# Settling in pipelined groups, residual sums made in the output projection, the last convolution tap on ScalarE

**Trace summary.** The page is one execution under the profiler, slowest core; times in us unless marked ns, Lnnn a source line. Parts: engine busy times, 40 slices in busy tenths (PEclk is TensorE's granted clock), DMA queues, the critical chain, the costliest instruction groups (busy, mean ns, idle before and its releaser), DMA issues. The chain is left out here.

```text
span 3368.3 us, 55601 instructions
## 1 busy us (share of the span) xinstructions
PE 2838.2 (84%) x20256; PEld 2085.0 (62%) x20256; DVE 1912.1 (57%) x3932; ACT 1480.3 (44%) x2587; POOL 1682.0 (50%) x1846
## 2 busy tenths in 40 slices
PE   6999999999999997599991129989888969869998
PEld 2444555554555545499991117868686858759997
DVE  1466766676767666244445858393847535424443
ACT  3665656566666652245440115242433314325443
POOL 5666666666666651477763422011020205657775
PEclk9999999999999997699995559989999989879999
DMA  4731111111101000345433343241414139645442
GB/s 145 227 99 33 33 32 33 32 48 48 32 33 32 26 26 27 128 161 179 144 118 101 128 137 89 66 129 56 138 25 154 26 124 279 222 146 179 149 164 87
DMA packets 225312, 339.80 MB, mean 101 GB/s; under 512 B 37463, under 2 KB 133849, under 8 KB 223568
## 3 DMA queue, kind: packets, MB, share of 16 engines
q1 hardware_dynamic: 204368, 282.57, 27.2%
q0 software_dynamic: 16384, 45.99, 3.6%
q10 hardware_dynamic: 4352, 8.39, 0.6%
HBM read 206.70 MB, written 134.82 MB: 101 GB/s over the span
## 5 line engine op out<-in xcount | busy, mean ns | idle before, releaser
L399 POOL TENSOR_SCALAR a_e<-a_e 128x512 f32<-128x512 f32 x640 | 404.2, 632 | 114.1 <-ACT a_e L714 64.0
L934 DVE TENSOR_TENSOR a_weight<-a_ps,keep 128x512 int32<-128x512 int32 x640 | 396.7, 683 | 88.0 <-PE a_ps L531 88.0
L714 ACT ACTIVATE a_e<-a_ps 128x512 f32<-128x512 f32 x640 | 330.2, 603 | 263.6 <-PE a_ps L506 263.3
L1140 PE MATMUL e_ps<-e_w_halves,e_hT 128*128 128x256 f32 x3072 | 376.1, 284 | 0.0
L1140 PEld LDWEIGHTS e_ps<-e_w_halves,e_hT 128*128 128x128 f32 x3072 | 370.6, 192 | 0.2
L1125 PE MATMUL e_ps<-e_rowsT,e_w_halves 128*128 128x512 f32 x1536 | 359.0, 393 | 4.2 <-DVE e_rowsT L1173 4.2
L708 ACT ACTIVATE a_weight<-a_weight 128x2048 f32<-128x2048 f32 x160 | 305.4, 1909 | 110.5 <-DVE a_weight L934 110.5
L1160 ACT ACTIVATE e_ps<-e_ps,e_b 128x512 f32<-128x512 f32 x256 | 169.4, 662 | 371.1 <-PE e_ps L1125 358.0
L1125 PEld LDWEIGHTS e_ps<-e_rowsT,e_w_halves 128*128 128x128 f32 x1536 | 289.4, 190 | 64.3 <-issue 5.0
L1479 POOL TENSOR_TENSOR s_tbd<-s_qv,head_of 128x2048 f32<-128x2048 f32 x8 | 30.8, 3874 | 552.2 <-ACT s_qv L1707 552.2
L1179 DVE TENSOR_TENSOR e_hT<-e_ps,e_hT 128x512 fp32r<-128x512 f32 x256 | 177.1, 692 | 213.3 <-ACT e_hT L1162 213.3
(11 more groups left out here) (241 smaller groups left out, 5697.5 us busy)
## 6 DMA issues: line engine op xcount, KB each, us to landing
e_w<-in_w SPq DMA_DIRECT2D x64, 1024.0 KB, 10.7
rows<-a_row SPq DMA_DIRECT2D x8, 4128.0 KB, 30.0
e_rows<-rows SPq DMA_DIRECT2D x32, 1032.0 KB, 5.1
s_hb<-hT SPq DMA_DIRECT2D x64, 512.0 KB, 4.0
yT<-s_yts SPq DMA_DIRECT2D x64, 256.0 KB, 2.0
o_yT<-yT SPq DMA_DIRECT2D x16, 1024.0 KB, 7.2
a_x<-in_x SPq DMA_DIRECT2D x16, 512.0 KB, 5.2
a_xres<-in_x SPq DMA_DIRECT2D x16, 512.0 KB
```

Of the source, the lines that this page charges most:

```text
L399: pool.tensor_scalar(unit, unit, HIGH, LOW, ALU.min, ALU.max).then_inc(clip_step, 1)
L714: act.activation(e_ring[:, G % E_RING, r, :], ps[:, unit_no["E", n, g, r] % BANKS, :], ACT.Exp, scale=0.25).then_inc(exp_done, 1)
L934: dve.tensor_tensor(w_ring[:, G % W_RING, r, :].bitcast(I32), ps[:, unit_no["W", n, g, r] % BANKS, :].bitcast(I32), keep[:, KEEP[g % 5], : ...
L1140: last = pe.matmul(ps[:, 6 + t % 2, 0:D], hT[:, a, j, t * P:(t + 1) * P], w2_halves[:, b, j, :], start=((a, b, j) == terms[0]), stop=((a, ...
```

**Starting point.**

| what | value |
|---|---|
| time, median of 3 | 3364.72 us (3364.46 to 3366.82) |
| profiled execution, its own time | 3370.07 us |
| its span | 3368.3 us |
| mean granted TensorE clock | 0.915 of full speed |
| busy over the span | PE 84%, VectorE 57%, ScalarE 44%, GpSimd 50% |
| settling | from 1786.5 us (its first load is issued) to about 1997 us |
| state space | to about 2744 us (its last output transpose) |
| output projection, its residual sums | 2764.6 to 2919.3 us |
| last scatter issued | 2956.3 us |

**Reference program.**

```python
def rmsnorm(x, w): return x * rsqrt(mean(x * x) + 1e-6) * w
x = x + attention(layernorm(x))            # 16 batches of 512 tokens, width 256
x = x + ffn(layernorm(x))                  # 16 experts, capacity 512 of 8192 tokens
z = layernorm(x)                           # (x - mean) / sqrt(var + 1e-5)
u = rmsnorm(z, norm_w) @ Win + b_in        # 256 -> 512 channels
u = causal_conv(u, conv_w, 4 taps) + conv_b
h[t] = h[t-1] @ A + u[t] * B;  y[t] = h[t] @ C   # per channel, 16 states
x = x + (y @ Wout + b_out + z)
x = x + ffn(layernorm(x))
```

**Change tried.** Settling works out both norms from one set of statistics: GpSimd makes 1/sqrt(var + 1e-5), and from it the variance of z and the joint scale, in a chain of ten small operations a group; VectorE scales x of group s - 2 after the statistics of group s. Loops are unrolled, x has four buffers, h and hT two, and there are four pairs of PSUM banks. The sum x + z + bias is no longer stored. Two factors per token, 1 + rstd and -mean * rstd, stay on the chip, and the output projection makes the sum two batches ahead from x: ScalarE scales and shifts, GpSimd adds the bias. GpSimd's counts now stand in front of the scatters. In the convolution ScalarE makes the product of the last tap straight from PSUM, with a second buffer for the sum.

```diff
+    XS, SETS = 4, 4
...
         @block.sync
         def _(sp):
...
+            for g in range(groups):
+                if g >= XS:
+                    sp.wait_ge(h_ready, START + g - XS + 1)
+                sp.dma_start(x[:, g % XS], x_t[g]).then_inc(x_loaded[g % XS], 16)
+                if g == 0:
+                    sp.dma_start(nw[:, :], norm_w).then_inc(weights_in, 16)
...
         @block.gpsimd
         def _(pool):
...
+            done = [0]
+
+            def link(ins):
+
+                done[0] += 1
+                ins.then_inc(chain, 1)
+                pool.wait_ge(chain, START + done[0])
+
+            for g in range(groups):
+                mean, var = mv[:, g % XS, :, 0], mv[:, g % XS, :, 1]
+                pool.wait_ge(mv_ready, START + g + 1)
+                link(pool.tensor_scalar(veps[:, :], var, LN_EPS, None, ALU.add))
+                link(pool.tensor_tensor(rstd[:, :], veps[:, :], c["power"][:, :], ALU.pow))
+                link(pool.tensor_tensor(square[:, :], var, rstd[:, :], ALU.mult))
+                link(pool.tensor_tensor(square[:, :], square[:, :], rstd[:, :], ALU.mult))
+                link(pool.tensor_scalar(square[:, :], square[:, :], EPS, None, ALU.add))
+                link(pool.tensor_tensor(scale[:, g % XS, :], square[:, :], c["power"][:, :], ALU.pow))
+                pool.tensor_tensor(scale[:, g % XS, :], scale[:, g % XS, :], rstd[:, :], ALU.mult)\
+                    .then_inc(scale_ready, 1)
+                link(pool.tensor_tensor(lowered[:, :], mean, rstd[:, :], ALU.mult))
+                pool.tensor_scalar(gain[:, g, :], rstd[:, :], 1.0, None, ALU.add)
+                link(pool.tensor_scalar(shift[:, g, :], lowered[:, :], -1.0, None, ALU.mult))
 
         @block.tensor
         def _(pe):
-            with pe.Fori(0, groups) as g:
+            for g in range(groups):
                 pe.wait_ge(h_ready, START + g + 1)
-                pe.wait_ge(hT_ready, START + 2 * g)
+                if g >= SETS:
+                    pe.wait_ge(hT_ready, START + DC * (g - SETS + 1))
                 for k in range(DC):
                     for t in range(TILES):
-                        last = pe.transpose(ps[:, k, t * P:(t + 1) * P], h[:, t, k * P:(k + 1) * P], ident[:, :])
+                        last = pe.transpose(ps[:, 2 * (g % SETS) + k, t * P:(t + 1) * P],
+                                            h[:, g % 2, t, k * P:(k + 1) * P], ident[:, :])
                 last.then_inc(hT_full, 1)
 
         @block.scalar
         def _(act):
...
+            act.wait_ge(weights_in, START + 16)
+            for g in range(groups):
                 act.wait_ge(hT_full, START + g + 1)
-                act.wait_ge(hT_stored, START + 16 * g)
+                if g >= 2:
+                    act.wait_ge(hT_stored[g % 2], START + 16 * (g // 2))
                 for k in range(DC):
-                    act.activation(hT[:, k, :], ps[:, k, :], ACT.Copy, scale=nw[:, k:k + 1]).then_inc(hT_ready, 1)
-                act.wait_ge(hT_ready, START + 2 * g + 2)
-                act.dma_start(hT_d[:, :, bass.ds(g * SEQ, SEQ)], hT[:, :, :]).then_inc(hT_stored, 16)
-            act.wait_ge(hT_stored, START + 16 * groups)
+                    act.activation(hT[:, g % 2, k, :], ps[:, 2 * (g % SETS) + k, :], ACT.Copy, scale=nw[:, k:k + 1])\
+                       .then_inc(hT_ready, 1)
+                act.wait_ge(hT_ready, START + DC * (g + 1))
+                act.dma_start(hT_d[:, :, g * SEQ:(g + 1) * SEQ], hT[:, g % 2]).then_inc(hT_stored[g % 2], 16)
+            for u in range(2):
...
         @block.vector
         def _(dve):
...
+            def statistics(g):
+                dve.wait_ge(x_loaded[g % XS], START + 16 * (g // XS + 1))
+                for t in range(TILES):
+                    last = dve.bn_stats(stats[:, g % XS, t, :], x[:, g % XS, t, :])
+                last.then_inc(stats_ready, 1)
+                dve.wait_ge(stats_ready, START + g + 1)
+                apart(dve, c)
+                for t in range(TILES):
+                    last = dve.bn_aggr(mv[:, g % XS, t, :], stats[:, g % XS, t, :])
+                last.then_inc(mv_ready, 1)
+
+            def normalise(g):
+                dve.wait_ge(scale_ready, START + g + 1)
+                if g >= 2:
+                    dve.wait_ge(hT_full, START + g - 1)
+                for t in range(TILES):
+                    last = dve.tensor_scalar(h[:, g % 2, t, :], x[:, g % XS, t, :], mv[:, g % XS, t, 0:1],
+                                             scale[:, g % XS, t:t + 1], ALU.subtract, ALU.mult)
                 last.then_inc(h_ready, 1)
-                assert done[0] == steps, done
-
-            with dve.Fori(0, groups // 2 - 1) as i:
-                for u in range(2):
-                    turn(2 * i + u, u, i + 1, False)
-            for u in range(2):
-                turn(groups - 2 + u, u, groups // 2, u == 1)
+
+            for s in range(groups + 2):
+                if s < groups:
+                    statistics(s)
+                if s >= 2:
...
@@ -1578,9 +1545,9 @@
                 def project(b):
                     pe.wait_ge(hb_loaded[b % 2], START + 16 * (BATCH // 2) * q + 16 * (b // 2 + 1))
                     if b >= 2:
-                        pe.wait_ge(u_ready, START + BATCH * q + b - 1)
+                        pe.wait_ge(acc_ready, START + BATCH * q + b - 1)
                     else:
...
@@ -1686,6 +1653,10 @@
                         act.wait_ge(ut_ready, START + BATCH * q + b - 1)
                     act.activation(upad[:, b % 2, KW - 1:], ps[:, b % 2, :], ACT.Identity, bias=bias[:, 0:1])\
                        .then_inc(u_ready, 1)
+                    if b == 0:
+                        act.wait_ge(offset_ready, START + q + 1)
+                    act.activation(acc[:, b % 2, :], ps[:, b % 2, :], ACT.Identity, bias=offset[:, 0:1],
+                                   scale=taps[:, KW - 1:KW]).then_inc(acc_ready, 1)
...
@@ -1739,21 +1710,23 @@
             dve.wait_ge(zeroed, START + 2)
             with dve.Fori(0, QC) as q:
                 dve.wait_ge(loaded, START + 160 * q + 160)
+
+                dve.scalar_tensor_tensor(out=offset[:, :], in0=taps[:, KW - 1:KW], scalar=bias[:, 0:1], in1=bias[:, 1:2],
+                                         op0=ALU.mult, op1=ALU.add).then_inc(offset_ready, 1)
                 for b in range(BATCH):
+                    dve.wait_ge(acc_ready, START + BATCH * q + b + 1)
                     dve.wait_ge(u_ready, START + BATCH * q + b + 1)
-                    dve.wait_ge(ut_ready, START + BATCH * q + b)
-                    u = upad[:, b % 2, :]
-                    dve.tensor_scalar(acc[:, :], u[:, KW - 1:], taps[:, KW - 1:KW], bias[:, 1:2], ALU.mult, ALU.add)\
-                       .then_inc(conv_step, 1)
+                    u, sums = upad[:, b % 2, :], acc[:, b % 2, :]
                     for k in range(1, KW):
-                        dve.wait_ge(conv_step, START + KW * (BATCH * q + b) + k)
-                        dve.scalar_tensor_tensor(out=acc[:, :], in0=u[:, KW - 1 - k:KW - 1 - k + SEQ],
-                                                 scalar=taps[:, KW - 1 - k:KW - k], in1=acc[:, :],
+                        if k > 1:
+                            dve.wait_ge(conv_step, START + (KW - 1) * (BATCH * q + b) + k - 1)
+                        dve.scalar_tensor_tensor(out=sums, in0=u[:, KW - 1 - k:KW - 1 - k + SEQ],
+                                                 scalar=taps[:, KW - 1 - k:KW - k], in1=sums,
                                                  op0=ALU.mult, op1=ALU.add).then_inc(conv_step, 1)
-                    dve.wait_ge(conv_step, START + KW * (BATCH * q + b) + KW)
+                    dve.wait_ge(conv_step, START + (KW - 1) * (BATCH * q + b + 1))
 
                     dve.transpose(ut[:, :, :, b].rearrange("p i c -> p c i"),
-                                  acc[:, :].rearrange("p (c t) -> p c t", t=CHUNK)).then_inc(ut_ready, 1)
+                                  sums.rearrange("p (c t) -> p c t", t=CHUNK)).then_inc(ut_ready, 1)
 
                 dve.wait_ge(tc_loaded, START + 16 * GRP * (q + 1))
                 dve.wait_ge(t_spread, START + q)
...
 
...
@@ -1864,9 +1841,14 @@
             def load(g):
                 u = g % 2
                 sp.dma_start(yT[:, u], y_t[g]).then_inc(loaded[u], 16)
-                sp.dma_start(xr[:, u], xr_t[g]).then_inc(loaded[u], 16)
+
+            def load_tokens(g):
+                sp.dma_start(xr[:, g % XS], xr_t[g]).then_inc(x_loaded[g % XS], 16)
 
             load(0)
+            for g in range(XS):
+                load_tokens(g)
+            sp.dma_start(bo[:, :], b_out.rearrange("(a e) -> a e", a=1).broadcast_to([P, D])).then_inc(weights_in, 16)
             sp.dma_start(wg_sb[:, :, :], wg.rearrange("(c p) e -> p c e", p=P)).then_inc(routing_in, 16)
```

(150 more changed lines are left out.)

**Estimate beforehand.** It took the old settling as bounded by a chain, the new one by GpSimd, and the projection by TensorE: 3364.7 - 108 (settling) - 24 (last tap) + 3 (projection) = 3236 us, between 3212 and 3262 us.

**After the run.** The kernel now needs 3.8% less time.

The changed kernel takes 3236.34 us (median of 4, 3233.17 to 3240.27) beside 3364.86 us for the kernel before on the same chip: a ratio of 0.9617, 95% interval 0.9606 to 0.9628. Its profiled execution has a span of 3238.6 us, 129.7 us less than before.

What follows compares the result with a forecast made beforehand.

Steps and rivals of the forecast that it cites:

- a chain and not an engine bounded the old settling: Settling before: 16 groups take 210 us, 13.1 us each, bounded by steps following one another, VectorE busy only 156.5 us.
- GpSimd's chain of ten small operations bounds the new one: New settling: two powers and eight small operations take 4.4 to 5.8 us a group; 100 us replace 210, gaining 108.
- Filling and draining: New settling: starting and emptying the overlapped groups adds about 20 us to the 70 to 93 us of sixteen groups.
- The last tap on ScalarE: State space: moving 64 taps of 0.55 us off VectorE gains little in the first quarter, some 8 us in each other.
- The output projection: Bounded by TensorE, 157.7 of 166 us; longer GpSimd turn, later start and shorter drain together lose 3 us.
- The start: Output projection: TensorE starts behind four token loads and the bias, 6 us lost.
- The pace: Output projection: GpSimd's longer turn, with 16 bias adds of 2.33 us, loses some 5 us.
- a turn of GpSimd of 10.7 us against a pace of 10.2 us: Output projection: power 1.05, four scatters with gaps 5.8, counts 1.4 and 2.4 us make GpSimd's turn; some 5 us lost.
- its slow case: GpSimd and VectorE block each other: settling keeps 13 us a group, bias adds delay projection batches over 2 us; 3390 us, slower 0.02.
- Counts in front of scatters: Output projection: GpSimd's counts placed ahead of its scatters shorten the drain by 8 us.

**Why the prediction was right, and where a step of it was off.**

The main cause is the settling. A group of 512 tokens took 12.1 us before, as a chain between VectorE and GpSimd, and takes 4.56 us now; the stretch went from 208.9 to 90.0 us. With the new settling put alone into the old kernel the time falls by 121.7 us, from 3362.6 to 3240.9 us, nearly all of the 128.5 us that the whole change brings.

- **That a chain and not an engine bounded the old settling** was right, and both cures work. With one set of statistics but no overlap a group takes 6.9 us; with overlap 4.56 us. Over the whole kernel the overlap is worth 37 us of the settling's gain. What is left, some 82 us, came with the shorter chain; the unrolled loops and added buffers are in it too and were not tried apart. The forecast gave 13.1 us a group, but that is the stretch over 16 and holds its filling and draining; the trace has 12.1 us.
- **What made the old chain so long** was in part the two engines holding each other up, which the forecast did not price here. GpSimd's bias add stretched VectorE's scaling from 1.36 to 3.21 us a group, some 30 us in all, and VectorE stood 14.4 us behind powers that its own sum had stretched. These 44 us, an estimate from the trace of the kernel before, are over half of the 82 us. No run takes them out by themselves.
- **That GpSimd's chain of ten small operations bounds the new one** was right, near its lower bound: two powers at 1.05 us and eight others, 4.56 us where 4.4 to 5.8 us was given. One more power in the chain made the kernel 16 us longer, nearly the 16 x 1.13 us that it would cost with no room at all. The term was mis-sized, 108 us forecast and 119 us measured, because the middle of the range allowed for VectorE's scaling to hold GpSimd up. It doesn't: the powers take 1.05 us throughout, where the mean was 1.47 us before. Filling and draining take 17 us where 20 us was given.
- **The last tap on ScalarE** was forecast at 24 us and gives 21.5 us alone. The first quarter won 3.6 us and the others 6.1 us each in the traces (forecast: little, and 8). TensorE's waits for the last transposed batch, 16.8 us in all before, are gone. A new wait takes the place of an old one: the first product on ScalarE needs an offset that VectorE makes only after the 16 old transposes, so ScalarE stands 12.7 us at the head of each of three quarters and TensorE 9.0 us, where TensorE stood 10.9 us before for loads of the transposed h.
- **The output projection** was the step that failed: 3 us lost forecast, 16.1 us measured. The start was near (TensorE now waits for the bias behind four token loads: 6 us forecast, 4.7 measured in the first sum). The pace was forecast to lose 5 us and lost 14.3 us (from the first to the last residual sum 154.0 us before, 168.3 us now). The forecast's own figures, a turn of GpSimd of 10.7 us against a pace of 10.2 us, give 8 us over 16 batches and not 5. The sum of GpSimd's own work was near (10.6 us measured, with the scatters in their old place), but VectorE was taken as free beside it. Twelve short instructions of VectorE last 1.0 to 3.1 us around the bias adds, against 0.13 to 0.25 us for each without them, 28 us more in all, and GpSimd then waits for VectorE. The forecast had this blocking only in its slow case, at over 2 us a batch; it came at 0.95 us a batch. The settling of the kernel before showed the same add holding VectorE up in every group, so the term could have been priced from that trace. Without the bias add the sums take 150.0 us in place of 168.3 us and the kernel 3219.9 us. That VectorE's standing still, apart from GpSimd's longer turn, costs time was not tried by itself; the two go together in every run.
- **TensorE's own share of that loss** was no term of the forecast. Of the 14.3 us, 7.4 us are added idle time of TensorE (9.7 us, 2.4 before), and 6.9 us are the same 866 matmuls taking longer (158.6 us, 151.6 before) at a mean granted clock of 0.95 in place of 0.99. Without the bias add they take 148.5 us at a clock of 1.00. That the idle time brings the lower clock was not tried apart.
- **Counts in front of scatters** were forecast to shorten the drain by 8 us. They shorten it by 2.9 us and lengthen the sums by 4.1 us; with the scatters put in front again the kernel takes 3234.6 us, no different. The forecast left out that each row buffer comes free later: VectorE waits 26.8 us for buffers with the counts in front, and not at all without. That these waits make the 4.1 us is argued and not shown, for without the bias add they are longer still (36.3 us) and the sums are quick.

The total came out at 3236 us because the settling gave 11 us more than forecast and the projection lost 13 us more: two errors that cancel. That the sum met the measured time to 1 us is luck.

**What to carry to other kernels.**

Where a stage keeps no engine busy and its groups run one at a time, price two gains apart: the time of what leaves the chain, and what overlap then saves until one engine's turn sets the pace. When work is moved to GpSimd beside a busy VectorE, price it on both engines, and check that the loop has room for it. Look in the profile for an instruction whose longest duration is far above its median (here 2.4 us against 0.34 us): it shows which pairs hold each other up before anything is moved. When a stage's order is changed to shorten the drain, follow the buffers that come free later through the steady state too.

**What the runs showed of the hardware.**

A 128x1024 add of GpSimd with both inputs in SBUF (2.35 us) held up some instructions of VectorE and not others. In the changed kernel a difference of 128x64 elements, two SBUF inputs, took 2.60 us beside it, and a 128x4 addition of a constant up to 3.0 us; statistics of 128x256 kept their time. In the kernel before, the first of four 128x256 scalings took 2.42 us beside the same add, where the median was 0.34 us. The timeline of one such pair:

```profile
2728.61 2.60 DVE L2073 TENSOR_TENSOR o_below<-o_logit,o_best 128x64 f32<-128x64 f32 x1
2728.76 2.35 POOL L1875 TENSOR_TENSOR o_xr<-o_xr,o_bo 128x1024 f32<-128x1024 f32 x1
```

It agrees with the Trainium skill, "SBUF — State Buffer", section "Who interferes with whom": VectorE and GpSimd share a pair of ports under an exclusive lock, and a VectorE instruction with two SBUF inputs meets a GpSimd instruction that reads SBUF; one with a single input outside the two-port modes doesn't. With the scatters in front of the counts again, four statistics of one input each ran beside a bias add (from 2729.54 us, the add from 2729.12 to 2731.48 us) and took 1.40 us, as they do without one. The addition of a constant and the scaling have one SBUF input each and were held up all the same; in which mode they ran no run shows.

A power on 128x4 elements costs GpSimd 1.04 us, five times the 0.20 us of a product of the same size. In a chain of linked operations the next starts 0.28 us after the start of such a product.
